# Attention decoder layer on one core: q and k terms kept once in DRAM, repeated by the reads

## The diff under test

The scratch holds each of the three terms of q and of k once (write of 64 KB each, three writes of q and three of k in a chunk), in the order term, q or k, feature, head, token. Each of six loads in a chunk fills 16, 32 or 48 stack rows; q's loads read one term 3, 2 or 1 times, k's loads read its first 3, 2 or 1 terms. A stack row is then 4 KB that lie together in DRAM. The rows of a stack are ordered pair by pair instead of feature by feature. The semaphore count follows the six loads.

```diff
+    STACK_ROWS = ((0, 3), (3 * HD, 2), (5 * HD, 1))
...
-        scratch = nc.dram_tensor("qk_scratch", (CHUNKS, 2, P, NB, S), bf16, kind="Internal").ap()
+        scratch = nc.dram_tensor("qk_scratch", (CHUNKS, 3, 2, HD, HH, S), bf16, kind="Internal").ap()
...
             def write_terms(i, parts=(0, 1)):
-                terms = qk_terms[:, i % TERMS]
-                q_rows, k_rows = scratch[i, 0], scratch[i, 1]
-                for n, (made, dst, src) in enumerate((
-                        (term0, q_rows[:, 0:3], terms[:, 0:1, 0].broadcast_to([P, 3, S])),
-                        (term0, k_rows[:, 5:6], terms[:, 0:1, 1]),
-                        (term1, q_rows[:, 3:5], terms[:, 1:2, 0].broadcast_to([P, 2, S])),
-                        (term1, k_rows[:, 3:5], terms[:, 0:2, 1]),
-                        (term2, q_rows[:, 5:6], terms[:, 2:3, 0]),
-                        (term2, k_rows[:, 0:3], terms[:, 0:3, 1]))):
-                    if n // 4 in parts:
+                for n, made in enumerate((term0, term1, term2)):
+                    if n // 2 in parts:
                         sp.wait_ge(made, i + 1)
-                        sp.dma_start(dst, src).then_inc(chunk_written[i], 16)
+                        for e in range(2):
+                            sp.dma_start(scratch[i, n, e].rearrange("d h s -> h d s"), qk_terms[:, i % TERMS, n, e]) \
+                                .then_inc(chunk_written[i], 16)
 
             def load_stacks(i):
                 b, hf = divmod(i, 2)
+                if b >= 2:
+                    sp.wait_ge(turned_done, H * (b - 2) + HH * (hf + 1))
                 sp.wait_ge(chunk_written[i], 16 * NB)
-                if b >= 2:
-                    sp.wait_ge(turned_done, H * (b - 2) + HH * (hf + 1))
-                for e, stack in enumerate((q_stack, k_stack)):
-                    sp.dma_start(stack[b % 2][0:NROW, hf * HH:(hf + 1) * HH, :],
-                                 scratch[i, e].rearrange("(h d) e n -> (d e) h n", d=HD)) \
+                heads = slice(hf * HH, (hf + 1) * HH)
+                for q_term, (row, n) in enumerate(STACK_ROWS):
+                    q_rows = scratch[i, q_term, 0].rearrange("d h s -> d (h s)")
+                    k_rows = scratch[i, 0:n, 1].rearrange("n d h s -> n d (h s)")
+                    sp.dma_start(q_stack[b % 2][row:row + n * HD, heads, :],
+                                 q_rows[None, :, :].broadcast_to([n, HD, HH * S])) \
+                        .then_inc(stacks_loaded[b % 2][hf], 16)
+                    sp.dma_start(k_stack[b % 2][row:row + n * HD, heads, :], k_rows) \
                         .then_inc(stacks_loaded[b % 2][hf], 16)
...
-                        pe.wait_ge(stacks_loaded[b % 2][h // HH], 32 * (b // 2 + 1))
+                        pe.wait_ge(stacks_loaded[b % 2][h // HH], 16 * NB * (b // 2 + 1))
```

More of the change, by code:

```diff
@@ L301, in write_terms @@
             def write_terms(i, parts=(0, 1)):
-                terms = qk_terms[:, i % TERMS]
-                q_rows, k_rows = scratch[i, 0], scratch[i, 1]
-                for n, (made, dst, src) in enumerate((
-                        (term0, q_rows[:, 0:3], terms[:, 0:1, 0].broadcast_to([P, 3, S])),
-                        (term0, k_rows[:, 5:6], terms[:, 0:1, 1]),
-                        (term1, q_rows[:, 3:5], terms[:, 1:2, 0].broadcast_to([P, 2, S])),
-                        (term1, k_rows[:, 3:5], terms[:, 0:2, 1]),
-                        (term2, q_rows[:, 5:6], terms[:, 2:3, 0]),
-                        (term2, k_rows[:, 0:3], terms[:, 0:3, 1]))):
-                    if n // 4 in parts:
+                for n, made in enumerate((term0, term1, term2)):
+                    if n // 2 in parts:
                         sp.wait_ge(made, i + 1)
-                        sp.dma_start(dst, src).then_inc(chunk_written[i], 16)
+                        for e in range(2):
+                            sp.dma_start(scratch[i, n, e].rearrange("d h s -> h d s"), qk_terms[:, i % TERMS, n, e]) \
+                                .then_inc(chunk_written[i], 16)
             def load_stacks(i):
                 b, hf = divmod(i, 2)
-                sp.wait_ge(chunk_written[i], 16 * NB)
                 if b >= 2:
                     sp.wait_ge(turned_done, H * (b - 2) + HH * (hf + 1))
-                for e, stack in enumerate((q_stack, k_stack)):
-                    sp.dma_start(stack[b % 2][0:NROW, hf * HH:(hf + 1) * HH, :],
-                                 scratch[i, e].rearrange("(h d) e n -> (d e) h n", d=HD)) \
+                sp.wait_ge(chunk_written[i], 16 * NB)
+                heads = slice(hf * HH, (hf + 1) * HH)
[6 more added lines that the diff above has]
+                    sp.dma_start(k_stack[b % 2][row:row + n * HD, heads, :], k_rows) \
                         .then_inc(stacks_loaded[b % 2][hf], 16)
```

## The computation

```
q = (x @ w_q.T).reshape(B, S, H, Hd)      # B=4, S=256, H=16, Hd=16
k = (x @ w_k.T).reshape(B, S, H, Hd)
v = (x @ w_v.T).reshape(B, S, H, Hd)
scores = einsum('bqhd,bkhd->bhqk', q, k) / sqrt(Hd)
o = einsum('bhqk,bkhd->bqhd', softmax(scores), v).reshape(B, S, D)
x = layernorm(x + o @ w_o.T)
x = layernorm(x + smooth_quant_expert(x, side, ctx))
x = layernorm(x + (fwht(silu(x @ W1.T) * (x @ W3.T)) @ W2.T))
```

## Baseline

| | before |
|---|---|
| median of 3 runs | 272.6 us (272.18 to 273.19) |
| span of the profiled execution | 266.8 us |
| TensorE matmul busy | 201.9 us, 76% |
| VectorE busy | 180.3 us, 68% |
| ScalarE busy | 131.9 us, 49% |
| DMA queue of SyncE: packets, bytes | 33024, 19.47 MB |
| packets under 512 B, under 2 KB, under 8 KB (all queues, cumulative) | 1536, 34560, 35328 |
| HBM read, written | 15.86 MB, 7.34 MB |
| DMA on the chain that ended last, k_stack loads | 5% |
| score matmuls idle until a k_stack load landed | 10.6 us |

### Profiler output for the unedited kernel

How to read it: one execution, slowest core, us unless ns; L and a number is a source line. 1 busy time by engine, 2 the same in 40 slices (tenths; PEclk the granted TensorE clock), 3 DMA queues, 4 the chain that set the end, 5 groups by cost and what they waited for, 6 DMA issues and landing times.

```text
span 266.8 us, 4127 instructions
## 1 busy us (share of the span) xinstructions
PE 201.9 (76%) x1552; PEld 163.0 (61%) x1552; DVE 180.3 (68%) x408; ACT 131.9 (49%) x198; POOL 64.1 (24%) x65
## 2 busy tenths in 40 slices
PE   2775796894747668578988977889676976859993
PEld 2671185661426555457776866677555966758993
DVE  1538848784596797696679998656676855855344
ACT  4449746635293566272589462379653124311320
POOL 3025014100775303311110421310412211441001
PEclk9997579798897998689999999999999999997999
DMA  6599999969800232431000200100000010000101
GB/s 208 169 249 254 263 318 322 325 182 314 214 2 0 44 116 74 104 93 28 0 0 2 59 4 0 43 0 0 2 0 0 2 39 1 2 1 0 42 0 39
DMA packets 35348, 23.47 MB, mean 88 GB/s; under 512 B 1536, under 2 KB 34560, under 8 KB 35328
## 3 DMA queue, kind: packets, MB, share of 16 engines
q1 hardware_dynamic: 33024, 19.47, 26.8%
q10 hardware_dynamic: 2304, 3.74, 4.4%
HBM read 15.86 MB, written 7.34 MB: 87 GB/s over the span
## 4 chain that ended last, share of the span: by engine, by line
PE 39%; DVE 31%; ACT 8%; DMA 8%; issue 7%; POOL 5%; SPq 0%; POOLq 0%; DVEq 0%; ACTq 0%
PE bank L975 12%; DMA k_stack<-qk_scratch 5%; PE bank L1145 4%; PE bank L1254 4%; PE bank L1103 3%; PE bank L1163 3%; DVE scaled L749 3%; PE bank L1056 3%; DVE qmax L752 3%; DVE x L726 2%; PE bank L1086 2%; DVE stats L717 2%; POOL rstd L370 2%; PE bank L1069 2%; DVE quant L762 2%
## 5 line engine op out<-in xcount | busy, mean ns | idle before, releaser
L534 ACT ACTIVATE probs<-bank 128x512 f32<-128x512 f32 x64 | 37.4, 596 | 41.4 <-PE bank L1086 37.9
L771 DVE TENSOR_REDUCE rowmax<-bank 128x2 f32<-128x512 f32 x64 | 42.8, 686 | 11.0 <-PE bank L1069 10.2
L975 PE MATMUL bank<-x2t_hi,w_hi 128*128 128x256 f32 x128 | 38.7, 303 | 0.0
L975 PE MATMUL bank<-x2t_hi,w_lo 128*128 128x256 f32 x128 | 36.2, 283 | 0.0
L975 PE MATMUL bank<-x2t_lo,w_hi 128*128 128x256 f32 x128 | 36.2, 283 | 0.0
L1069 PE MATMUL bank<-k_stack,q_stack 96*128 96x256 bf16 x128 | 28.7, 315 | 8.2 <-DMA k_stack<-qk_scratch 5.0
L1086 PE MATMUL bank<-q_stack,k_stack 112*128 112x256 bf16 x128 | 26.4, 290 | 4.4 <-ACT probs L534 4.4
L975 PEld LDWEIGHTS bank<-x2t_hi,w_hi 128*128 128x128 f32 x128 | 24.5, 191 | 1.2 <-issue 0.8
L370 POOL TENSOR_TENSOR rstd<-vareps,minus_half 128x2 f32<-128x2 f32 (+1 forms) x13 | 9.0, 690 | 67.6 <-DVE vareps L722 50.6
L975 PEld LDWEIGHTS bank<-x2t_lo,w_hi 128*128 128x128 f32 x128 | 24.5, 191 | 0.1
L975 PEld LDWEIGHTS bank<-x2t_hi,w_lo 128*128 128x128 f32 x128 | 24.2, 189 | 0.0
(11 more groups left out here) (135 smaller groups left out, 489.3 us busy)
## 6 DMA issues: line engine op xcount, KB each, us to landing
qk_scratch<-qk_terms SPq DMA_DIRECT2D x16, 192.0 KB, 3.3
q_stack<-qk_scratch SPq DMA_DIRECT2D x8, 384.0 KB, 4.6
k_stack<-qk_scratch SPq DMA_DIRECT2D x8, 384.0 KB, 5.8
qk_scratch<-qk_terms SPq DMA_DIRECT2D x16, 128.0 KB, 2.9
w_raw<-in_w_gate_up ACTq DMA_DIRECT2D x4, 512.0 KB, 6.0
qk_scratch<-qk_terms SPq DMA_DIRECT2D x16, 64.0 KB, 3.4
side_t<-in_side_cols SPq DMA_DIRECT2D x1, 1024.0 KB, 6.7
x_tok<-in_x_rows SPq DMA_DIRECT2D x1, 1024.0 KB, 9.8
```

The source lines that it names most:

```text
L534: nc.scalar.activation(probs[:, g % RING, :], turned_ps[g % 2][:], ACT.Exp, scale=SCALE).then_inc(exp_done, 1)
L771: nc.vector.tensor_reduce(out=rowmax[:, b % 2, :, h], in_=score_ps[g % 2][:].rearrange("p (t n) -> p t n", t=TT), axis=AX.X, op=ALU.max).t ...
L975: last = nc.tensor.matmul(dst, w, m, start=(i == 0), stop=(i == n - 1))
```

## A guess before measuring

TensorE was taken to wait for data going out to DRAM and back; gains of 1.3 us (write), 0.8 us (third chunk's load) and 1.6 us (third batch's load) made 3.7 us, giving 269.0 us, from 265.3 to 272.8 us.

## Timing with the edit

Slower: a run takes 20.6% more time than it did.

The changed kernel takes 325.5 us (324.2 to 327.0, 4 runs) against 272.4 us (270.1 to 273.2): the ratio is 1.206, 95% interval 1.193 to 1.219. It is 53 us slower, where 269.0 us had been predicted. The profiled execution has a span of 324.3 us against 266.8 us.

What follows compares the result with a forecast made beforehand.

Steps and rivals of the forecast that it cites:

- 5.78 us becomes 1.6 us of issues and an estimated 3.4 us of landing: Load of the third chunk, in TensorE's chain of waits: six issues instead of two, yet a gain of 0.8 us.
- the same 5.0 us for the third batch: Load of the third batch: 6.61 us was to become 5.0 us, a gain of 1.6 us.
- The term for the write: Write before the third chunk's load: halved bytes, landing 3.4 us instead of 4.70 us, a gain of 1.3 us.
- The prediction's own case for a slower kernel: Small loads land as late as now, issues add 1.6 us at two places, write gives nothing: 275.5 us; slower had 0.09.
- its 512-byte pieces cost more than their bytes: Third batch's load, around 58 us: DMA engines two to four tenths busy, load still 6.61 us, so small pieces seemed costly.
- about 80% busy up to 40 us: VectorE from 20 to 40 us: might eat part of the early 2.1 us; taken to cancel against landings shorter than 3.4 us.
- 1.6 us for four more load issues: SyncE's queue: a chunk's last load starts about 1.6 us later, at about 0.4 us for each further issue.

## Looking back

### Why the prediction was wrong

**The main cause.** The changed kernel took 325.5 us instead of 272.4 us because its loads of q and k from DRAM are written with the repetition (q) or the term (k) as the outermost dimension, 3 or 2 long, and such a transfer runs on that many DMA engines, not on sixteen. While the changed kernel waited, its DMA share was 0.24 with 83 GB/s, against 1.04 with 266 GB/s in the kernel before. With the feature (16) put outermost and nothing else altered, the kernel took 280.4 us; with twelve loads of 16 rows for each half batch 287.9 us, and with these twelve narrowed from 16 to 2 in the outermost dimension, and nothing else altered, 343.9 us (one run). The Trainium skill has this rule ("DMA: Bandwidth & Descriptors", section "Why a DMA increments its semaphore by 16 and not by 1"): a transfer from SyncE's queue uses the largest number up to 16 that divides the sizes of the slowest dimension longer than one on both sides. By that rule, the four large loads of a chunk run on 3, 3, 2 and 2 engines and the two small ones on 16. The traces agree with it in the count of the loads' packets in flight at once: two or three in 82% of the time in the changed kernel, two in 88% of it in the two-wide one.

The size fits too. That the four large loads share their engines shows in the packets: on engines of their own there would be up to ten in flight, not two or three. So the loads of 192 KB on three engines and of 128 KB on two bring 64 KB each to two of the engines, 256 KB in a chunk, and the small loads add a 4 KB packet each: 66 packets. With all loads two wide it is 96, and on sixteen engines 12. The recorded 4096-byte packets of SyncE's queue give:

| kernel | mean time of a packet | packets on the busiest engine, estimate | their sum | first to last packet of a chunk (first four chunks) |
|---|---|---|---|---|
| changed | 205 ns | 66 | 13.5 us | 12.8 to 13.9 us |
| twelve loads, two wide | 171 ns | 96 | 16.5 us | 16.3 to 17.5 us |
| feature outermost | 292 ns | 12 | 3.5 us | 4.1 to 5.2 us |

**How 3 busy engines cost 53 us.** A chunk's loads can't be issued before the last write of its terms has landed, and that write is issued behind the loads of the chunk before. It landed 11 to 12 us after its issue instead of 4.7 us. Which engines it ran on isn't recorded, but with the feature outermost the one that was waited for landed after 2.7 us, so the delay comes from the narrow loads. The period of a chunk went from 6.2 to 6.6 us to 15.5 to 16.6 us. It cost 29.2 us by the fourth chunk, 39.2 us by the issue of the third batch's first load, and 51.5 us by the third batch's first score matmul, the last step because it took 19 us from that load's issue to the matmul instead of 7 us. The other queue suffered as well: the Hadamard matrix, 64 KB, landed after 21.3 us instead of 7.6 us. The clock added a little: TensorE was granted half its clock in the stalls, and its busy time rose from 201.9 to 207.1 us. The span ended 57.5 us late; the last 6 us weren't followed up.

**The step that failed.** The prediction said of the third chunk's load that "5.78 us becomes 1.6 us of issues and an estimated 3.4 us of landing", and used the same 5.0 us for the third batch. In the changed kernel the third chunk's loads moved packets until 15.4 us after their first issue, and in the third batch 19 us passed from the first load's issue to the first score matmul. The 3.4 us were the landing of a 64 KB write that has 128 rows outermost on both sides. Taking it over for a load [3, 16, 2048] left out how the transfer is split over engines. The term for the write failed with it: it was to land after 3.4 us instead of 4.70 us, and landed after 11 to 12 us behind the narrow loads. The prediction's own case for a slower kernel, 275.5 us (1.6 us at two places on 272.6 us are 275.8 us), let each load land as late as before and so left out the same. The diff showed it: the `None` that broadcasts stands in front of the 16. With sixteen engines 3.4 us would have been near: with the feature outermost the six kinds of load had medians of 3.7 to 4.1 us from issue to landing. But the last load of the third batch's first half, the one waited for, still took 6.45 us.

**A reading that failed.** The prediction took the DMA engines for two to four tenths busy around 58 us, and concluded from the load's 6.61 us that its 512-byte pieces cost more than their bytes. Those tenths are the slices from 87 to 127 us. While that load was under way the DMA share of the kernel before was 0.78 to 1.13:

```profile
57.80:60.00 2.20, 1.81 (x24) 1.11 (x24) 1.52 (x4) 0.83 (x2) 0.00 (x0) 1.00 0.78 205
60.00:62.00 2.00, 0.64 (x5) 0.11 (x2) 1.93 (x5) 0.13 (x1) 0.00 (x0) 1.00 1.13 261
62.00:64.00 2.00, 0.39 (x2) 0.11 (x2) 0.62 (x3) 1.98 (x3) 0.00 (x0) 1.00 1.12 262
```

So the 1.6 us that larger pieces were to gain there had no ground in the trace. (VectorE, which the prediction took for about 80% busy up to 40 us, was so up to 33 us, and about half busy from there.)

**The larger pieces.** The packets don't bear them out either. A 4096-byte packet had a median of 159 ns, 26 GB/s on an engine, in the narrow kernels; with the feature outermost, where sixteen engines carry the loads, it was 292 ns, 14 GB/s. The 512-byte packets of SyncE's queue in the kernel before, loads and writes together, took 32 ns in the mean, 16 GB/s. In the time, 512-byte pieces with contiguous writes took 286.0 us, against 287.9 us for 4 KB pieces with scattered writes. These two kernels differ in the writes too, so the pieces' own effect on the time isn't separated.

**The gain from fewer bytes.** The prediction counted 1.3 us for a shorter landing of the writes, since half the bytes are written. The bytes fell (HBM written 7.34 to 4.19 MB), but no run shows a gain in time from it: with the loads on sixteen engines the kernel was still 4.2% slower than before (3.3 to 5.2%), and SyncE's queue then waited only 1.0 us for writes. A shorter landing didn't need fewer bytes: with all bytes written, but each load of the kernel before split into three, the write that had taken 4.70 us took 3.21 us. No run takes away bytes alone.

**The issues.** The prediction charged 1.6 us for four more load issues of 0.4 us, at each of two places. The last load of the third batch's first half was issued later after its first by more than that, 2.7 us, both with the feature outermost and in the kernel before with its loads split. Splitting alone took 277.4 us against 271.0 us, ratio 1.026, which is more than half of the 4.2% by the medians, though the intervals (1.6 to 3.7% and 3.3 to 5.2%) leave that open. Four more issues of 0.45 us in a chunk cost next to nothing in the first four chunks, where they fell into a wait. With the feature outermost they did: an issue of its loads took 0.59 us at the median and one of its writes 0.57 us instead of 0.49 us, so the queue was full, a chunk's period was 7.4 to 7.7 us instead of 6.2 to 6.6 us, and the fourth chunk's loads began 4.2 us late. That makes the longer issues a candidate for the 1.6% left; it wasn't shown.

### What to carry to other kernels

Before costing a transfer by its bytes, read the outermost dimension of both sides: if it is a broadcast or a small count (3 and 2 here), move a larger dimension, 16 here, in front of it. A load into a matmul's contraction rows can take any order of rows as long as both operands have the same. And when the page shows a wait for DMA beside a DMA share of a few tenths, the question is on how many engines the transfer lies and whether the issuing queue ever pauses, not how many bytes there are.

### What was unexpected

A narrow transfer delays others that aren't narrow: writes behind it on the same queue landed after 11 to 12 us instead of 4.7 us, and a 64 KB load on the other queue after 21.3 us instead of 7.6 us. The issuing queue was held up too: the issue of wo_sb took 8.28 us, and 2.32 us before. With the feature outermost the same load on the other queue landed after 8.1 us and the same issue took 0.59 us, so both go with the narrow loads.

The time of an issue depends on the form of the access. The load issues of 16 rows took 0.42 us at the median with the DRAM side in two dimensions, [16, 2048], and 0.58 us with the same bytes in three, [2, 8, 2048]. It isn't the narrowness: loads [16, 2 or 3, 2048] on sixteen engines took 0.59 us. The 64 KB write took 0.57 us scattered by head and feature and 0.43 us contiguous. Over twelve loads a chunk, 0.16 us more for each is 1.9 us. The form isn't all: in the kernel before, the q load and the k load of a chunk have the same form, and their issues took 0.33 and 0.54 us at the median, the shorter one behind a wait of the queue.
